# Reordered weight loads, smaller factor pieces and reordered pairs in a recommendation tower

## What was changed

Factor pieces become five of two pairs. The gathers' groups become (0 to 1), (2 to 6), (7 to 8), (9), and ScalarE repeats chunk 1's first two groups after pair 1 and the other two after pair 2's high half. In chunk 0's layer 1, pair 3 moves from the fourth place to the ninth, and the low halves of the first six pairs are summed four items later instead of two. Layer 1's weights are loaded behind chunk 0's gathers, layer 2's split weights ahead of chunk 0's factors, layer 2's whole weights behind chunk 1's gathers. ScalarE's splits move behind the left copies (layer 1) and behind layer 0's outputs (layer 2); GpSimd's low half of layer 2's weights moves behind chunk 1's right rows. The outputs of chunk 1's layer 0 are taken after pair 8 (six parts) and pair 9.

```diff
-PIECES = ((0, 2), (2, 5), (5, 10))
-GROUPS = ((0, 2), (2, 9), (9, 10))
+PIECES = ((0, 2), (2, 4), (4, 6), (6, 8), (8, 10))
+GROUPS = ((0, 2), (2, 7), (7, 9), (9, 10))
 LOW_BEHIND = 2
+FIRST_LOW_BEHIND = 4
...
-    (0, "L1"): ((0, None), (1, None), (2, "pool"), (3, None), (4, "pool"), (5, "pool"),
-                (6, "pool"), (7, "tile"), (8, "pool"), (9, "pool")),
+    (0, "L1"): ((0, None), (1, None), (2, "pool"), (4, "pool"), (5, "pool"), (6, "pool"),
+                (7, "tile"), (8, "pool"), (3, None), (9, "pool")),
...
+def low_behind(n):
+    return FIRST_LOW_BEHIND if n < CUT else LOW_BEHIND
 def sums_in_order():
     out = []
     for n, x in enumerate(ITEMS):
         out.append((x, "main"))
-        if n >= LOW_BEHIND and way(ITEMS[n - LOW_BEHIND]):
-            out.append((ITEMS[n - LOW_BEHIND], "low"))
-    return out + [(x, "low") for x in ITEMS[-LOW_BEHIND:] if way(x)]
+        out += [(ITEMS[m], "low") for m in range(n + 1) if m + low_behind(m) == n and way(ITEMS[m])]
+    return out + [(x, "low") for m, x in enumerate(ITEMS) if m + low_behind(m) >= len(ITEMS) and way(x)]
...
-LEFT_ROWS_AFTER = (0, "L1", 1)
+LEFT_ROWS_AFTER = {(0, "L1", 1): range(0, 2), (0, "L1", 2): range(2, len(GROUPS))}
...
-OUTPUTS_AFTER = {(0, "L1", 7): ((1, "L0"), (0, 1, 2)), (0, "L1", 8): ((1, "L0"), (3, 4, 5)),
-                 (0, "L1", 9): ((1, "L0"), (6,))}
+OUTPUTS_AFTER = {(0, "L1", 8): ((1, "L0"), (0, 1, 2, 3, 4, 5)), (0, "L1", 9): ((1, "L0"), (6,))}
... SyncE
-            sp.dma_start(to_split["L1"], w1_split).then_inc(w1_in, 16)
             sp.dma_start(bias_sb[:, :], biases).then_inc(bias_in, 16)
-            sp.dma_start(w_sb["L1"][:, :, :], w1).then_inc(whole_in, 16)
             for n, (at, end) in enumerate(GROUPS):
                 sp.wait_ge(gathered[0][n], 16 * (end - at))
-            sp.dma_start(to_split["L2"], w2_split).then_inc(w2_in, 16)
+            sp.dma_start(to_split["L1"], w1_split).then_inc(w1_in, 16)
+            sp.dma_start(w_sb["L1"][:, :, :], w1).then_inc(whole_in, 16)
             sp.wait_ge(left_copied_act, 3)
             sp.wait_ge(left_copied_dve, 1)
             store_x0(0)
+            sp.dma_start(to_split["L2"], w2_split).then_inc(w2_in, 16)
             sp.wait_ge(x0_stored[0], 16)
             for p in range(len(PIECES)):
                 load_spread(0, p)
+            for n, (at, end) in enumerate(GROUPS):
+                sp.wait_ge(gathered[1][n], 16 * (end - at))
             sp.dma_start(w_sb["L2"][:, :, :], w2).then_inc(whole_in, 16)
... GpSimd, behind the gathers
-            pool.wait_ge(high_w_ready, 2)
-            pool.tensor_tensor(low_w["L2"]..., ALU.subtract).then_inc(low_w_ready, 1)
+            pool.wait_ge(blank_ready, 3)
             for n, (at, end) in enumerate(GROUPS):
                 pool.wait_ge(gathered[1][n], 16 * (end - at))
             ...
             pool.tensor_copy(shifted("right"), shifts_of(1)).then_inc(right_rows_ready, 1)
+            pool.wait_ge(high_w_ready, 2)
+            pool.tensor_tensor(low_w["L2"]..., ALU.subtract).then_inc(low_w_ready, 1)
... ScalarE
-            act.wait_ge(w1_in, 16)
-            split_weights("L1")
             act.wait_ge(blank_ready, 3)
             for n in range(len(GROUPS)):
                 repeat_left(0, n)
             act.wait_ge(bias_in, 16)
             for n in range(1, LEFT_COPIES):
                 copy_left_bank(0, n)
-            act.wait_ge(w2_in, 16)
-            split_weights("L2")
+            act.wait_ge(w1_in, 16)
+            split_weights("L1")
             ...
                     first_output(half, part)
                 first_rest(half)
+            act.wait_ge(w2_in, 16)
+            split_weights("L2")
             for item in ITEMS:
                 if way(item):
                     take_high(item)
-                if item == LEFT_ROWS_AFTER:
+                if item in LEFT_ROWS_AFTER:
                     act.wait_ge(left_done[0], LEFT_COPIES)
-                    for n in range(len(GROUPS)):
+                    for n in LEFT_ROWS_AFTER[item]:
                         repeat_left(1, n)
... VectorE
-                for p, (at, _) in enumerate(PIECES):
-                    if item == (0, "L1", at):
-                        dve.wait_ge(spread_in[0][p], 16 * FPT)
+                if item[:2] == (0, "L1"):
+                    dve.wait_ge(spread_in[0][g // 2], 16 * FPT)
```

More of the change, by code:

```diff
@@ L381, in _ @@
                 gather(1, j)
-            pool.wait_ge(high_w_ready, 2)
-            pool.tensor_tensor(low_w["L2"][:, :, :].rearrange("p t s -> p (t s)"), to_split["L2"],
-                               high_w["L2"][:, :, :].rearrange("p t s -> p (t s)").bitcast(F32),
-                               ALU.subtract).then_inc(low_w_ready, 1)
+            pool.wait_ge(blank_ready, 3)
             for n, (at, end) in enumerate(GROUPS):
@@ L395, in _ @@
             pool.tensor_copy(shifted("right"), shifts_of(1)).then_inc(right_rows_ready, 1)
+            pool.wait_ge(high_w_ready, 2)
+            pool.tensor_tensor(low_w["L2"][:, :, :].rearrange("p t s -> p (t s)"), to_split["L2"],
+                               high_w["L2"][:, :, :].rearrange("p t s -> p (t s)").bitcast(F32),
+                               ALU.subtract).then_inc(low_w_ready, 1)
             for item in ITEMS:
@@ L566, in product @@
                 if item == FIRST_OF[1, "L1"]:
-                    for p in range(len(PIECES)):
-                        dve.wait_ge(spread_in[1][p], 16 * FPT)
-                for p, (at, _) in enumerate(PIECES):
-                    if item == (0, "L1", at):
-                        dve.wait_ge(spread_in[0][p], 16 * FPT)
+                    for piece_in in spread_in[1]:
+                        dve.wait_ge(piece_in, 16 * FPT)
+                if item[:2] == (0, "L1"):
+                    dve.wait_ge(spread_in[0][g // 2], 16 * FPT)
                 if way(item) == "tile":
```

## The computation

```python
for idx, (W, b) in enumerate(params):            # w0 (39,39,128), w1 and w2 (39,64,128)
    z = jnp.einsum('bhd,bkd,hks->bsd', x0, xk, W) + b[None, :, None]
    z = jax.nn.relu(z)
    if idx != n_layers - 1:
        xk = z[:, :half, :]
        direct.append(z[:, half:, :])
    else:
        direct.append(z)
logit = jnp.sum(jnp.concatenate(direct, axis=1), axis=-1)
...
e = jnp.stack([tbl_0[ids[:, 0]], ..., tbl_38[ids[:, 38]]], axis=1)
z = _L0_rec_ref(e, ...)                          # x0 = xk = e, (512, 39, 16)
h = jnp.concatenate([z.reshape(z.shape[0], -1), dense_ctx], axis=1)
h = jnp.maximum(h @ W_top1 + b_top1, 0.0)
h = jnp.maximum(h @ W_top2 + b_top2, 0.0)
y = h @ W_top3
```

## Baseline

| | before |
|---|---|
| time, median of 3 runs | 128.69 us (128.64 to 129.08) |
| profiled execution: time; span of its slowest core | 128.81 us; 126.6 us |
| PE (TensorE matmul) busy | 100.6 us, 79% |
| DVE (VectorE) busy | 79.5 us, 63% |
| ACT (ScalarE) busy | 63.1 us, 50% |
| POOL (GpSimd) busy | 78.0 us, 62% |
| chain that ended last, by engine | PE 60%, POOL 12%, DMA 10%, ACT 9%, issue 6%, DVE 1% |
| DMA queue of SyncE | 10.45 MB, 33.6% of 16 engines |

### Its profile

The page is one execution under the profiler, slowest core; times in us unless marked ns, Lnnn a source line. Parts: engine busy times, 40 slices in busy tenths (PEclk is TensorE's granted clock), DMA queues, the critical chain, the costliest instruction groups (busy, mean ns, idle before and its releaser), DMA issues.

```text
span 126.6 us, 1094 instructions; the slowest of 8 cores (122.2 to 126.6 us)
## 1 busy us (share of the span) xinstructions
PE 100.6 (79%) x374; PEld 67.4 (53%) x374; DVE 79.5 (63%) x83; ACT 63.1 (50%) x82; POOL 78.0 (62%) x49
## 2 busy tenths in 40 slices
PE   0039759994840299999955999999999999999992
PEld 0014159982210285955533677666676876766660
DVE  1000094995790025199955898999989899993301
ACT  4001544768500707100899969886998936330200
POOL 1878770578891941930538997789768999910000
PEclk9999977999999559999999999999999999999959
DMA  2797048269997001399997000000000000000000
GB/s 33 248 303 206 6 80 258 29 136 226 254 204 178 6 5 26 51 203 232 220 203 254 3 0 0 5 0 0 0 0 0 0 0 0 0 5 0 0 0 0
DMA packets 4053, 10.67 MB, mean 84 GB/s; under 512 B 1226, under 2 KB 2219, under 8 KB 3644
## 3 DMA queue, kind: packets, MB, share of 16 engines
q1 hardware_dynamic: 3408, 10.45, 33.6%
q0 software_dynamic: 640, 0.16, 1.8%
HBM read 10.44 MB, written 0.16 MB: 84 GB/s over the span
## 4 chain that ended last, share of the span: by engine, by line
PE 60%; POOL 12%; DMA 10%; ACT 9%; issue 6%; DVE 1%; DVEq 0%
PE psum L699 20%; PE psum L689 18%; POOL gat L358 12%; PE psum L707 10%; DMA gat<-table_dram,index 9%; PE psum L662 5%; PE psum L669 3%; ACT high L425 3%; ACT left_rows L410 2%; PE psum L781 2%; ACT psum L462 2%; PE psum L712 2%; DMA ids_sb<-ids_dram 1%; DVE logit L599 1%; ACT left L452 1%
## 5 line engine op out<-in xcount | busy, mean ns | idle before, releaser
L366 POOL TENSOR_TENSOR low<-prod,high 128x1024 fp32r<-128x1024 f32 x21 | 50.0, 2399 | 17.8 <-ACT high L425 17.7
L582 DVE TENSOR_TENSOR prod<-spread,psum 128x1024 f32<-128x1024 f32 x31 | 36.7, 1214 | 2.9 <-ACT psum L462 2.9
L699 PE MATMUL psum<-high,high_w_L 128*128 128x512 f32 x58 | 24.9, 429 | 10.1 <-ACT high L425 10.1
L689 PE MATMUL psum<-prod,w_sb 128*128 128x512 f32 x60 | 28.5, 598 | 2.4 <-DVE prod L556 1.9
L425 ACT ACTIVATE high<-prod 128x1024 fp32r<-128x1024 f32 x21 | 21.9, 1054 | 12.2 <-DVE prod L582 11.8
L358 POOL DMA_INDIRECT gat<-table_dram,index x20 | 20.9, 1046 | 10.3 <-issue 5.5
L699 PE MATMUL psum<-high,low_w_L 128*128 128x512 f32 x58 | 23.3, 402 | 0.0
L707 PE MATMUL psum<-low,high_w_L 128*128 128x512 f32 x58 | 21.6, 453 | 0.0
L699 PEld LDWEIGHTS psum<-high,high_w_L 128*128 128x128 f32 x58 | 11.1, 192 | 16.2 <-issue 9.2
L689 PEld LDWEIGHTS psum<-prod,w_sb 128*128 128x128 f32 x60 | 10.9, 189 | 13.0 <-issue 9.8
L536 DVE TENSOR_TENSOR prod<-left,psum 128x512 f32<-128x512 f32 (+3 forms) x15 | 12.2, 860 | 5.2 <-PE psum L669 5.1
(11 more groups left out here) (46 smaller groups left out, 82.6 us busy)
## 6 DMA issues: line engine op xcount, KB each, us to landing
spread<-x_rows SPq DMA_DIRECT2D x8, 320.0 KB, 8.4
spread<-x_rows SPq DMA_DIRECT2D x8, 192.0 KB, 5.2
spread<-w_split_dram SPq DMA_DIRECT2D x1, 1024.0 KB, 5.9
spread<-x_rows SPq DMA_DIRECT2D x8, 128.0 KB, 3.6
spread<-w_split_dram SPq DMA_DIRECT2D x1, 896.0 KB
w_sb<-w_dram SPq DMA_DIRECT2D x2, 384.0 KB
w_sb<-w0a_dram SPq DMA_DIRECT2D x1, 512.0 KB, 5.0
spread<-w0b_dram SPq DMA_DIRECT2D x1, 512.0 KB, 6.3
```

The source lines that it names most:

```text
L366: pool.tensor_tensor(low[:, h, :, :], prod[:, RING_AT[item] % RING, :, :], high[:, h, :, :].bitcast(F32), ALU.subtract).then_inc(pool_low, 1)
L582: dve.tensor_tensor(to, spread[:, c, g, :].unsqueeze(1).to_broadcast([P, 2, N]), x[c][:, :, :], ALU.mult).then_inc(prod_done, 1)
L689: last = pe.matmul(z[c], w_sb[kind][:, at + t, :], prod[:, RING_AT[item] % RING, t, :], start=starts and t == 0, stop=ends and t == 1)
L699: pe.matmul(z[c], v[kind][:, at + t, :], high[:, h, t, :], start=starts and t == 0 and v is high_w, stop=False)
```

## A guess before measuring

It took the arrival of chunk 1's rows, landing at 40.9 us with work in line behind it, to bound the kernel: 128.69 - 3.8 - 1.0 = 123.9, so 124.0 us, between 121.7 and 126.3.

## Timing with the edit

The kernel now needs 3.8% less time.

The changed kernel takes 124.07 us (median of 4 runs, 123.01 to 125.90) against 128.66 us before in the same comparison (128.45 to 129.08): a ratio of 0.962, with a 95% interval of 0.9505 to 0.9734. The profiled execution took 123.01 us; the span of its slowest core is 120.9 us against 126.6.

What follows compares the result with a forecast made beforehand.

Steps and rivals of the forecast that it cites:

- Work taken from behind the landing: Chunk 1's rows to left transposes: early repeats and pair 2's sum cut 4.71 us to 0.9, saving 3.8 us.
- the landing: Arrival of the last of chunk 1's gathered rows, on TensorE's input chain: left near 40.9 us.
- Pair 3 moved behind layer 0: Chunk 0's layer 1, between left and right transposes: moving the pair saves up to 1.72 us, taken as 1.0.
- Smaller pieces: Chunk 0's factor loads: smaller pieces may let the gathers through earlier, worth up to 3 us, not in the sum.
- The order of the weight loads: Layer 2's split weights share the factors' stretch but start some 2 us earlier: rows still land near 40.9 us.
- The late subtraction on GpSimd: Layer 2's weights, 4.54 us now after the landing: charged nothing, since low sums wait four items instead of two.

## Review

### Why the prediction was right, and which of its terms were not

The forecast of 124.0 us met 124.07, but not all of its terms did: one was zero, and others that were left out took its place. The terms are read on the slowest core of one execution each, 5.8 us apart, where the medians are 4.6 apart.

**Work taken from behind the landing: predicted 3.8 us, right, and the main cause.** Before, chunk 1's left transposes stood behind the landing of its last rows by 4.51 us on the slowest core (40.89 to 45.40): repeats, pair 2's high half and its sum. After, it is 0.42 us (40.30 to 40.72), so 4.09 us went. Seven of the eight cores show the same: 4.51 or 4.52 us before, 0.41 to 0.66 after. With only the finer groups and the split repeats added to the kernel before, it took 126.08 us against 129.26, a gain clear of noise (ratio 0.9665 to 0.9834). With all repeats put back behind pair 1 and everything else as changed, the distance was 2.46 us again and the kernel took 126.56 us, 2.5 more than the change, though the intervals overlap and part of it is the clock, which fell on that run's slowest core. So ScalarE's order, with gathers grouped so that seven rows can be repeated early, carries some 2.5 to 3.2 us of the kernel's time. The middle one of the eight cores' spans in the profiled executions gives a wider range: 125.4 us before and 122.3 with the split repeats added, 119.8 after and 121.0 with the repeats put back. What of the 4.09 the second run did not give back is the earlier repeat of all rows but the last (1.57 us for repeats behind the landing before, 0.36 now) and pair 2's sum at the higher clock (2.04 us before, 1.17 in that run).

**Pair 3 moved behind layer 0: predicted 1.0 us, wrong.** The step that failed was that a whole pair of 1.72 us between left and right transposes delays the right ones. With pair 3 back in its place the kernel took 124.20 us, and the right transposes began 4.75 us behind the left ones, as against 4.74 with it moved. They wait for the left copies and for pair 4's high half meanwhile; the prediction named that wait and then still charged most of the pair.

**The clock: not in the sum, about 1.1 us.** Before, TensorE stood idle for 7.27 us, the granted clock fell from 1.00 to 0.50, and the left transposes took 3.22 us; after, work is spread through the wait, the clock is 1.00 there on the slowest core, and they take 2.08. Together with the earlier start (45.40 to 40.72, 4.68 us: the 4.09 and a landing 0.59 earlier) that makes the 5.8 us by which the right transposes moved (51.29 to 45.46). So a term of 1.0 that was not there was made up for by one of 1.1 that I had not seen: the nearness of 124.0 to 124.07 is partly luck.

**Smaller pieces: named as worth up to 3 us, left out of the sum, and in fact 1.3 to 1.9.** With the three pieces of before and all else as changed, the kernel took 125.36 us; with five pieces and the old order of the loads, 123.50; with three pieces and the old order, 125.70. The pieces set two dates. The last row landed at 42.00 on the slowest core with three pieces and at 40.30 with five. Taken over the eight cores by GpSimd's copy of the rows, which waits for the last of them, five pieces bring the landing forward by 1.7 us in the new order of the loads (41.4 to 39.7 on average) and by 1.3 in the old one (40.2 to 38.9). Rows 2 to 6 came sooner as well, at 36.36 in place of 38.64. With three pieces and the old order they came at 38.61 and the last row by 40.06, and that left no time to put pair 2 ahead of the landing. The prediction took the landing as one date, of the last row, and left it where it was; the pieces move it, and the new order also hangs on the date of rows 2 to 6. The intervals of the runs with three pieces (0.9585 to 0.9842) and with five and the old order (0.9445 to 0.9698) overlap, so this size (125.36 less 124.07, and 125.36 less 123.50) is less sure than its direction, which the arrival of the rows shows by itself.

That a gather comes through sooner beside small pieces is shown by these runs; by what step is not. The Trainium skill, page "DMA: Bandwidth & Descriptors", section "Queues, rings and completion order", says that each DMA engine takes turns between the queues it has work for and finishes a whole packet before it switches. By that rule, shorter packets of the factors would let the gathers' turn come sooner. The trace agrees in direction, if what the profile counts as packets are the packets of that rule: for the same 10.67 MB it counts 4,821 packets, 153 of them of 8 KB or more, where it counted 4,053 and 409. It does not show the turns themselves.

**The order of the weight loads: predicted not to move the landing; in the kernel's time nothing can be told from it.** With five pieces, the old order took 123.50 us and the new one 124.07; with three, the old order took 125.70 and the new one 125.36. The landing did move: by the same copy on GpSimd it is later with the new order, by 0.8 us with five pieces (38.9 to 39.7) and by 1.2 with three (40.2 to 41.4), averages over cores that lie up to 3.7 us apart. So the landing stayed near where the prediction left it (40.89 before, 40.30 after) because the smaller pieces brought it forward and the new order put most of that back: luck again. The new order delays layer 1 too: its first product begins at 31.62 on the slowest core in place of 30.67, having waited 3.65 us for factors queued behind the 1.05 MB of split weights.

**The late subtraction on GpSimd: charged nothing, nearly right.** It now holds the loads of chunk 1's factors back to 47.24, and on the slowest core they arrive 0.84 us after the last other input of chunk 1's first product in layer 1. On the other seven cores the outputs come last and it costs nothing. It was not undone alone.

The time behind that product is nearly unchanged: from it to the end the slowest core needs 58.8 us before (67.82 to 126.6) and 58.5 after (62.42 to 120.9). So what was won by then, 5.4 us, comes through to the end.

### What to carry to other kernels

When an engine runs in order and waits for a transfer, look for work in its queue that does not need the transfer, and cut the waiting work so finely that only the last small part follows the landing; then ask when each part of the data lands, not only the last. Small gathers that share the DMA engines with large loads may come sooner if the loads move in smaller pieces, and filling a wait on TensorE pays a second time where the wait was long enough for its clock to fall.

### What the runs showed of the hardware

In one execution (three pieces and the old order of the loads) the same sixteen 128-column transposes took 1.97 us on core 7 and 3.62 on core 6. On core 7 the granted clock had been 0.50 from 32 to 40, but TensorE had been at work since 35.22, and it was 1.00 when the transposes began at 42.37. On core 6 it was 1.00 up to 38; TensorE had nothing to do for 5.43 us, and the clock was 0.50 from 40 to 46, with the transposes at 42.55.

A third value, 0.81, stood in the changed kernel's profiled execution, on all eight cores from 58 to 60 and on cores 0 to 3 also from 40 to 42. From 72 to 110 it was 1.00 on every core, with TensorE busy for at least 37.5 of the 38 us.

With three pieces in place of five, and the factors' size and order the same, the gathers landed later: the rows 2 to 6 (8 KB each) at 38.64 in place of 36.36 us on the slowest cores, the last row at 42.00 in place of 40.30.
